# A two-layer decoder on eight cores: the identity made by GpSimd, paired maxima, and the last encoders by 128 tokens

## What was changed

The identity for the transposes is built by GpSimd instead of loaded; the rotary tables are split by halves, each with a semaphore of its own; and the last three packs of weights are issued after half 0's keys. Maxima over the cross scores are taken from two banks in one instruction. The bias of the encoders is a product over 128 rows, in bank 2 (half 1: two banks, 256 columns each), and waits for the exponentials; half 1's last transposes, copies and encoders go by 128 tokens. The products of zeros are placed anew (69 where there were 72; the ten and four at the start stay).

```diff
-PACK_A = dict(ident=P, wq=P, wq_sw=P, wk=P, wk_sw=P, wv=KVH * HD, head_mean=P, cos=S, sin=S, ...
+PACK_A = dict(wq=P, wq_sw=P, wk=P, wk_sw=P, wv=KVH * HD, head_mean=P, gain=1, in_group=REP, of_group=NG,
+              cos0=T, sin0=T, cos1=T, sin1=T, mix_d0=P, mix_d1=P, mix=2, wo=P)
...
+            sp.wait_ge(k_done[0], 1)
             for key in ("c", "d", "e"):
...
+            pool.affine_select(ident, ones[:, :], [[-1, P]], ALU.is_equal, 0.0, base=0, channel_multiplier=1
+                               ).then_inc(constants_set, 1)
...
+            def copy_last(c):
+                act.wait_ge(xnT_ps[1], LN_F1 + 1 + c)
+                act.activation(xnT[1][:, WIN + P * c:WIN + P * (c + 1)], bank[1][LAST_XNT[c]][:, tok(c)], ACT.Copy,
+                               accum_out=x_sum[:, 1 + c:2 + c]).then_inc(xnT_done[1], 1)
...
             def cross_maxima(b, l, c):
-                for g in range(NG):
-                    dve.wait_ge(xa_ps[b], (NG * NC + 1) * l + NG * c + g + 1)
-                    dve.tensor_reduce(shift[b][:, c, g, 0:GH], bank[b][g][:, 0:GK].rearrange("p (h k) -> p h k", k=S2),
-                                      AX.X, ALU.max).then_inc(xa_max[b], 1)
+                for g in (0, 2):
+                    dve.wait_ge(xa_ps[b], (NG * NC + 1) * l + NG * c + g + 2)
+                    dve.tensor_reduce(shift[b][:, c, g:g + 2, 0:GH],
+                                      banks[b][:, g:g + 2, 0:GK].rearrange("p g (h k) -> p g h k", k=S2),
+                                      AX.X, ALU.max).then_inc(xa_max[b], 2)
...
             def start_warm():
-                pe.wait_ge(zeros_set, 1)
+                pe.wait_ge(constants_set, ZEROS_SET)
                 keep_warm(bank[0][0], WARM_START)
                 pe.wait_ge(x_in[0], 16)
                 keep_warm(bank[0][0], 4)
-                pe.wait_ge(pack_in["a"], 16)
+                pe.wait_ge(constants_set, IDENT_SET)
...
             def encoder_bias(b):
-                pe.wait_ge(x_new[b], ADDED[LN_F1])
-                pe.matmul(bank[b][1][:, :], ones[0:1, :], b_enc[0:1, :].unsqueeze(1).broadcast_to([1, NC, NE * EH]),
+                pe.wait_ge(xexp_done[b], 2 * NPAIR)
+                pe.matmul(bank[b][2][:, :], ident[:, 0:1].broadcast_to([P, P]), b_enc[:, :].unsqueeze(1).broadcast_to([P, NC, NE * EH]),
                           start=True, stop=False, skip_group_check=True)
...
+            def last_bias(c):
+                if c:
+                    pe.wait_ge(x_new[1], ADDED[LN_F1])
+                else:
+                    pe.wait_ge(xexp_done[1], 2 * NPAIR)
+                pe.matmul(halves(bank[1][LAST_ENC[c]])[:, c, :], ident[:, 0:1].broadcast_to([P, P]), b_enc[:, :], start=True, stop=False,
+                          skip_group_check=True)
+
+            def last_encoder(c):
+                pe.wait_ge(xnT_done[1], X_LN[LN_F1] + c)
+                pe.matmul(halves(bank[1][LAST_ENC[c]])[:, c, :], xnT[1][:, WIN + P * c:WIN + P * (c + 1)], w("e", "w_enc"),
+                          start=False, stop=True, skip_group_check=True).then_inc(enc_ps[1], 1)
...
             start_warm()
             transpose_xn(0, LN_ATT0)
-            keep_warm(bank[0][1], 1)
             transpose_xn(1, LN_ATT0)
...
             project_heads(1, LN_ATT0, 'a')
+            keep_warm(bank[1][0], 1)
             window_masks(0)
...
             window_shift(0, 0)
+            keep_warm(bank[1][1], 1)
             window_shift(0, 1)
+            keep_warm(bank[1][1], 1)
             window_shift(0, 2)
             window_shift(0, 3)
-            keep_warm(bank[1][1], 1)
             window_transpose(0, 0)
-            keep_warm(bank[1][0], 3)
             window_transpose(0, 1)
-            keep_warm(bank[1][0], 1)
             window_transpose(0, 2)
...
-            keep_warm(bank[1][0], 5)
             transpose_shift(0, 0)
+            keep_warm(bank[0][1], 9)
             transpose_xn(1, LN_X0)
             cross_scores(0, 0, 0, FIRST)
-            keep_warm(bank[0][2], 1)
             cross_project(1, 0, FIRST)
...
             cross_scores(0, 0, 1, FIRST)
+            keep_warm(bank[0][0], 1)
             maxima_scores(1, 0, 0)
...
             cross_scores(1, 0, 1, FIRST)
+            keep_warm(bank[0][0], 1)
             cross_scores(1, 0, 1, LAST)
...
+            keep_warm(bank[0][0], 1)
             linear_products(0)
-            keep_warm(bank[1][0], 2)
             transpose_keys(1)
+            keep_warm(bank[1][0], 8)
             linear_states(1)
-            keep_warm(bank[1][0], 2)
             linear_values(0, 0)
...
             transpose_xn(1, LN_GATE)
+            keep_warm(bank[1][1], 1)
             maxima_scores(0, 1, 0)
             linear_output(1)
-            keep_warm(bank[1][0], 4)
             maxima_scores(0, 1, 1)
-            keep_warm(bank[1][0], 7)
+            keep_warm(bank[1][0], 6)
             transpose_shift(0, 1)
+            keep_warm(bank[0][1], 1)
             transpose_xn(1, LN_X1)
...
             maxima_scores(1, 1, 0)
-            keep_warm(bank[0][0], 1)
             cross_scores(0, 1, 1, FIRST)
...
             encoder_bias(0)
             cross_output(1, 1)
-            keep_warm(bank[0][0], 1)
             transpose_xn(0, LN_F1)
-            keep_warm(bank[0][2], 2)
-            encoder_bias(1)
-            encoders(0)
-            transpose_xn(1, LN_F1)
+            last_bias(0)
+            last_bias(1)
+            encoders()
+            transpose_last(0)
+            transpose_last(1)
             gram(0)
-            encoders(1)
+            last_encoder(0)
+            keep_warm(bank[0][2], 1)
+            last_encoder(1)
             gram(1)
```

More of the change, by code:

```diff
@@ L105, in sems @@
             return [sem(f"{name}_{b}") for b in range(NB)]
-        bank = [[ctx.enter_context(nc.psum_tensor(f"bank{b}{i}", [P, 512], F32)) for i in range(4)]
-                for b in range(NB)]
+        banks = [ctx.enter_context(nc.psum_tensor(f"banks{b}", [P, 4, 512], F32)) for b in range(NB)]
+        bank = [[banks[b][:, i, :] for i in range(4)] for b in range(NB)]
         packs = {}
@@ L119, in w @@
             return tile[:, lo:hi]
-        ident = w("a", "ident")
+        ident_all = sb("ident_all", [P, P])
+        ident = ident_all[:, :]
         rows = sb("rows", [P, 4, P])
@@ L131, in decoder_kernel @@
         zeros = sb("zeros", [P, 512], BF16)
-        b_enc = sb("b_enc", [1, NE * EH])
+        b_enc = sb("b_enc", [P, NE * EH])
         b_up = sb("b_up", [NE, P])
@@ L206, in decoder_kernel @@
         loss_gram = sb("loss_gram", [P, 2])
-        x_sum = sbs("x_sum", [P, 1])
+        x_sum = sb("x_sum", [P, 1 + NC])
+        x_total = sb("x_total", [P, 1])
         loss_bias = sb("loss_bias", [P, NE])
@@ L224, in decoder_kernel @@
         pack_in = {key: sem(f"pack_{key}_in") for key in packs}
-        tables_in, rows_in, small_in, ctx_in = (sem(n) for n in ("tables_in", "rows_in", "small_in", "ctx_in"))
+        rows_in, small_in, ctx_in = (sem(n) for n in ("rows_in", "small_in", "ctx_in"))
+        tables_in = sems("tables_in")
         SMALL = 16 * 7
-        eps_set, ones_set, zeros_set = sem("eps_set"), sem("ones_set"), sem("zeros_set")
-        pad_zero = sem("pad_zero")
+        constants_set = sem("constants_set")
+        ZEROS_SET, EPS_SET, ONE_SET, IDENT_SET, PADS_SET, ONES_SET = 1, 4, 5, 6, 8, 9
         v_room, x_one, shift_set, stack_set = (sems(n) for n in ("v_room", "x_one", "shift_set", "stack_set"))
@@ L284, in decoder_kernel @@
         NOW = slice(WIN, WIN + T)
+        GRAM_BANK = (1, 0)
+        LAST_XNT, LAST_ENC = (0, 3), (2, 1)
         def tok(c):
@@ L307, in _ @@
         def _(sp):
-            first = columns(PACK_A)[0]["cos"][0]
-            for b in HALVES:
-                sp.dma_start(X[b][:, :, :], d["x"][T * b:T * (b + 1)].rearrange("(c p) e -> p c e", p=P)).then_inc(x_in[b], 16)
+            first, second = (columns(PACK_A)[0][name][0] for name in ("cos0", "cos1"))
+            sp.dma_start(X[0][:, :, :], d["x"][0:T].rearrange("(c p) e -> p c e", p=P)).then_inc(x_in[0], 16)
+            sp.dma_start(X[1][:, :, :], d["x"][T:2 * T].rearrange("(c p) e -> p c e", p=P)).then_inc(x_in[1], 16)
             sp.dma_start(packs["a"][0][:, 0:first], d["pack_a"][:, 0:first]).then_inc(pack_in["a"], 16)
-            sp.dma_start(packs["a"][0][:, first:], d["pack_a"][:, first:]).then_inc(tables_in, 16)
+            sp.dma_start(packs["a"][0][:, first:second], d["pack_a"][:, first:second]).then_inc(tables_in[0], 16)
+            sp.dma_start(packs["a"][0][:, second:], d["pack_a"][:, second:]).then_inc(tables_in[1], 16)
             sp.dma_start(packs["m"][0][:, :], d["pack_m"]).then_inc(pack_in["m"], 16)
@@ L333, in _ @@
         def _(pool):
-            pool.memset(zeros[:, :], 0.0).then_inc(zeros_set, 1)
+            pool.memset(zeros[:, :], 0.0).then_inc(constants_set, 1)
             for i, value in enumerate((1e-5, 1e-6, 4e-5)):
[L336 to L340, removed]
```

(88 more changed lines are left out.)

9 lines of the change are left out of this document (3 added, 6 removed).

## What the kernel has to compute

```python
x = x + L0_attn(layernorm(x))     # 16 heads of 8, rotary, RMS norm of q and k, window of 32, 4 KV heads
x = x + L0_xattn(layernorm(x), ctx)                  # softmax over 77 context tokens, 16 heads
x = x + L0_ffn(layernorm(x))                         # gelu(x @ w1 + b1) @ w2 + b2
x = x + L1_attn(layernorm(x))                        # linear attention, causal, gated, layer norm
x = x + L1_xattn(layernorm(x), ctx)                  # as above, with a key padding mask
x = x + L1_ffn(layernorm(x))

def L1_ffn(x):                                       # x as (16, 128, 128): blocks of 128 tokens
    h = relu(einsum('btd,ndh->nbth', x, W_enc) + b_enc)          # 8 experts, 32 hidden
    recon = einsum('nbth,nhd->nbtd', h, W_dec) + b_dec
    top1 = argmin(mean((recon - x) ** 2, axis=(2, 3)), axis=0)   # per block, over the experts
    adp = connected_idx[top1]
    mid = relu(x @ W_down[adp] + b_down[adp])
    return x @ W_base + b_base + mid @ W_up[adp] + b_up[adp]
```

## The kernel as it stood

| | |
|---|---|
| time, median of three runs | 145.06 us (144.64 to 145.31) |
| profiled execution, its own time | 144.75 us |
| its span, slowest core | 143.0 us (141.6 to 143.0 over the cores) |
| granted TensorE clock | 0.997 to 1.0 on all cores |
| TensorE matmuls, busy | 129.4 us, 90% of the span |
| vector engine, busy | 88.8 us, 62% |
| ScalarE, busy | 78.7 us, 55% |
| GpSimd, busy | 20.8 us, 15% |
| products of zeros | 72, 22.9 us busy |
| chain that ended last | TensorE 76%, vector engine 13%, ScalarE 5%, issue 2% |

### Profiler output for the unedited kernel

How to read it: one execution, slowest core, us unless ns; L and a number is a source line. 1 busy time by engine, 2 the same in 40 slices (tenths; PEclk the granted TensorE clock), 3 DMA queues, 4 the chain that set the end, 5 groups by cost and what they waited for, 6 DMA issues and landing times.

```text
span 143.0 us, 3354 instructions; the slowest of 8 cores (141.6 to 143.0 us)
## 1 busy us (share of the span) xinstructions
PE 129.4 (90%) x1352; PEld 88.1 (62%) x1352; DVE 88.8 (62%) x261; ACT 78.7 (55%) x181; POOL 20.8 (15%) x55
## 2 busy tenths in 40 slices
PE   6999999989877999999889788998996999999890
PEld 2266766947654665679668555785664755456760
DVE  0608999393896875645875776846796961644240
ACT  3235438359615968896939684021814979723150
POOL 8300000002004200202000364000102000134500
PEclk9999999999999999999999999999999999999999
DMA  3999692000000000000000000000000000000000
GB/s 68 200 310 322 208 342 102 5 0 5 2 0 0 5 0 0 5 0 0 0 0 0 5 2 5 0 5 5 0 0 0 0 0 5 0 2 2 0 0 23
DMA packets 2340, 5.81 MB, mean 41 GB/s; under 512 B 507, under 2 KB 1300, under 8 KB 2068
## 3 DMA queue, kind: packets, MB, share of 16 engines
q1 hardware_dynamic: 2324, 5.59, 12.7%
HBM read 5.52 MB, written 0.07 MB: 39 GB/s over the span
## 4 chain that ended last, share of the span: by engine, by line
PE 76%; DVE 13%; ACT 5%; issue 2%; POOL 0%; DVEq 0%; ACTq 0%; POOLq 0%
PE bank L1168 12%; PE bank L1151 9%; PE bank L1340 5%; PE bank L1361 4%; PE bank L1349 4%; PE bank L1163 3%; DVE shift L879 3%; PE bank L1318 3%; PE bank L1172 3%; PE bank L1452 3%; PE bank L1514 3%; PE bank L1231 3%; PE bank L1246 2%; DVE win_probs L928 2%; PE bank L1431 2%
## 5 line engine op out<-in xcount | busy, mean ns | idle before, releaser
L1151 PE MATMUL bank<-zeros 128*128 128x512 bf16 x72 | 22.9, 428 | 1.3 <-POOL zeros L334 1.3
L360 POOL TENSOR_TENSOR X<-X,rows 128x256 f32<-128x256 f32 x6 | 4.4, 726 | 75.3 <-DVE xn L755 75.3
L441 ACT ACTIVATE lnv<-mv,eps 128x2 f32<-128x2 f32 x14 | 4.1, 296 | 20.1 <-DVE mv L750 20.0
L879 DVE TENSOR_REDUCE shift<-bank 128x4 f32<-128x308 f32 x32 | 12.9, 470 | 1.0 <-PE bank L1318 0.9
L1151 PEld LDWEIGHTS bank<-zeros 128*128 128x128 bf16 x72 | 7.4, 112 | 7.9 <-issue 3.7
L1340 PE MATMUL bank<-q_stack,k_stack 100*103 100x256 f32 (+1 forms) x48 | 10.0, 313 | 0.0
L870 DVE SCALAR_TENSOR_TENSOR q_stack<-bank,pack_b,q_stack 32x256 fp32r<-32x256 f32 x16 | 7.1, 477 | 4.5 <-ACT q_stack L512 4.4
L760 DVE TENSOR_TENSOR X<-X,bank 128x256 f32<-128x256 f32 x10 | 4.2, 420 | 8.2 <-PE bank L1172 7.0
L1168 PE MATMUL bank<-xnT_row,pack_b 128*128 128x256 f32 x32 | 7.9, 388 | 1.2 <-ACT xnT_row L454 0.9
L1340 PEld LDWEIGHTS bank<-q_stack,k_stack 100*103 100x103 f32 (+1 forms) x48 | 6.5, 169 | 3.5 <-ACT probs L525 1.5
L525 ACT ACTIVATE probs<-bank,mask_col 103x512 f32<-103x512 f32 (+1 forms) x12 | 7.8, 683 | 1.4 <-PE bank L1340 1.3
(11 more groups left out here) (206 smaller groups left out, 274.9 us busy)
## 6 DMA issues: line engine op xcount, KB each, us to landing
pack_b<-in_pack_b SPq DMA_DIRECT2D x1, 1272.5 KB, 11.3
pack_e<-in_pack_e SPq DMA_DIRECT2D x1, 1038.5 KB, 14.4
pack_a<-in_pack_a SPq DMA_DIRECT2D x1, 709.5 KB, 7.8
pack_c<-in_pack_c SPq DMA_DIRECT2D x1, 514.0 KB, 11.1
pack_d<-in_pack_d SPq DMA_DIRECT2D x1, 481.0 KB, 12.4
pack_a<-in_pack_a SPq DMA_DIRECT2D x1, 400.0 KB, 5.6
pack_m<-in_pack_m SPq DMA_DIRECT2D x1, 328.0 KB, 8.6
X<-in_x SPq DMA_DIRECT2D x2, 128.0 KB, 3.2
```

The costliest lines, as they stand in the source:

```text
L879: dve.tensor_reduce(shift[b][:, c, g, 0:GH], bank[b][g][:, 0:GK].rearrange("p (h k) -> p h k", k=S2), AX.X, ALU.max).then_inc(xa_max[b], 1)
L1151: pe.matmul(target[:, :], zeros[:, 0:P], zeros[:, :], start=True, stop=True)
```

## Expected

TensorE, busy for 90% of the span, was taken to set the pace, with the vector engine taking over at some waits. Gains of mainly 0.82 and 0.3 us summed to 1.1 us, 145.06 to about 143.9 us, range 142.8 to 145.1.

## Timing with the edit

The edit saved 1.4% of the run time.

The kernel after takes 143.03 us (median, 142.56 to 143.46) against 145.19 us for the kernel before in the same comparison: ratio 0.986, 95% interval 0.982 to 0.990, so 2.2 us faster (1.5 to 2.6). The forecast was 143.9 us.

The account below looks back on a forecast made before the run.

Parts of the forecast that it names:

- the start: First transposes, with the identity no longer loaded: they also stand behind fourteen products of zeros until 7.40 us; gain nothing, or 0.1 us.
- the end: Last stage with the encoders: 0.65 us plus 0.39 us off the chain, less 0.22 us added, together 0.82 us off.
- The three products of zeros: Last stage: three products of zeros on the chain go, winning 0.22 and 0.43 us.
- The product added between half 1's encoders: Last stage: one product of zeros is added there, costing 0.22 us.
- The split: Half 1's encoder by 128 tokens: its first ReLU runs under the second encoder, taking 0.39 us off the chain.
- the bias products' price: Bias products of the encoders in the last stage: they keep their columns, so their price was taken as unchanged.
- The paired maxima: Cross-score maxima: about 793 ns for 616 elements, 0.1 us net for each of three sets ending on the chain: 0.3 us.
- The products of zeros elsewhere: Moved products of zeros: +0.4 us in layer 0's cross attention, -0.4 us before layer 1's transposes and scores; counted as zero.
- the way to a slower time: Runs of nine and eight products of zeros before transposes and states: each overshooting its wait by 0.8 us gives 145.6 us.

## Afterwards

### Why the prediction named the right side and half of the size

The main cause is the last stage. With that stage alone put back as before, the stretch from half 1's last cross output to the last addition was 15.12 us, as in the kernel before, against 13.73 us: 1.39 us. The identity is the second: made by GpSimd in the kernel before, with nothing else changed, it took 0.69 us off all that follows (0.3 to 0.7 us over the profiled executions of all kernels that make it so). Against these stands a loss of 0.76 us in the linear attention. The last addition came 1.56 us earlier on the mean of the eight cores, the time 2.2 us (1.5 to 2.6). The 0.6 us between the two are as much as a late store cost the kernel before in its profiled execution (2.7 us on its slowest core, 1.6 us on the others), and they are not shown to come from the change.

The forecast was a gain of 1.1 us, to 143.9 us, within 142.8 to 145.1. The measured 143.03 us lies inside, but partly by luck, as the errors of the sum went both ways: the start and the end were put too low by 0.6 us each, and a loss of 0.76 us was not counted.

- The end, 0.82 us forecast, 1.39 us measured. The three products of zeros went for their full price: 0.22 us at the transposes of half 0 and 0.43 us behind them. Three terms were off. The product added between half 1's encoders was charged with 0.22 us; with it taken out alone nothing changed, as it runs while the first ReLU does. The split was priced by the ReLU (0.39 us); what left the chain is the second encoder, and the Gram products of half 1 came 0.43 us nearer to those of half 0. And the bias products' price was taken as unchanged: their own is (1.05 us), but with the bias over one row again in the kernel after, the products behind each were 0.19 us late, 0.38 us in all. Splitting half 1's bias took back about 0.07 us (1.12 us instead of 1.05).
- The start, "nothing, or 0.1 us", 0.6 to 0.7 us measured. This step failed. It rested on the slowest core, where the fourteen products of zeros and the load of the identity end within 0.1 us of each other. On another core TensorE stood idle for 1.49 us until the load had landed, at 7.9 us. Each step ahead of the transposes was read on one core, and the start differs from core to core.
- The paired maxima, 0.3 us forecast. The estimate for one, 793 ns, is what was measured (792). In layer 1 the pairs are worth 0.26 us on the chain, in layer 0 nothing. But with the maxima taken one bank at a time, the rest as after, the vector engine starts half 1's states without the pause of 0.41 us that it has after, so that the whole stretch from half 0's states to the last addition became 0.12 us shorter: pairing costs more here than it gives.
- The products of zeros elsewhere, counted as zero: 0.4 us more in layer 0's cross attention against 0.4 us less in layer 1. Neither shows: from half 1's first addition in layer 0 to half 0's states it takes 40.43 us in both kernels, and the fewer ones in layer 1 gained at most 0.06 us. The nine ahead of half 1's norm in layer 0 cost nothing either (2.85 us from the addition to the copy in both). The eight ahead of half 1's states do cost: with the products of the linear attention placed as before, the kernel after came 0.76 us earlier to its last addition, 0.39 us by the products and the rest by the pause they lay bare. The forecast had named this as the way to a slower time, 0.8 us at each of two places; it came about at one of them, and the gains were larger.

### What to carry to other kernels

Read the first microseconds on every core, not on the slowest alone: a load and a warm-up that end together on one core are up to 1.5 us apart on another, and only the later one is worth shortening. What a product of zeros costs depends on what the product behind it waits for: nothing while another engine is awaited, its full 0.22 us where the next product was ready, and 0.39 of their 1.73 us where eight of them outlast the wait. When a step is cut in two so that engines overlap, price what leaves the chain (here the second encoder), not what is moved beside it.

### What the hardware showed that was not expected

- A product over one row of 128 costs as much as one over 128 rows (1.05 us for 512 columns in two matmuls), but the full-height products behind it end 0.19 us later. Why is open.
- The vector engine can have its releaser and still start 0.41 us late. The pause stood at the first instruction of half 1's states in the kernel after and with its last stage put back (0.42 us), and was 0.04 us with the maxima apart, when eight more reductions of layer 0 had gone before. On core 2 a load of 8 KB of instructions begins 0.67 us behind the pause in the kernel after, and 4 us ahead of the same place, at 83.30 us, with the maxima apart. It begins at this place on every core of every kernel with paired maxima, 0.6 to 1.0 us behind the start of half 1's states, and 3.6 to 4.1 us ahead of it in every kernel with the maxima apart. With pairs and the products of the linear attention placed as before it begins there too, but the vector engine comes straight from the causal masks, and no pause shows. The Trainium skill, "Runtime: NRT & Kernel Launch", section "Instruction fetch mechanics", says that an engine fetches the next block of its instructions while it works on the present one, mostly hidden. That the pause is the step from one such block to the next fits all of these, but no run here isolates it.
- The fourteen products of zeros at the start, the same in every execution, end between 6.0 and 7.5 us, as the step from 427 to 216 ns comes earlier on some cores than on others, and on some not before the last of them.
